# Turning 128 x 16 softmax maxima into rows: VectorE block transpositions in place of an identity matmul

## The diff under test

The identity matmul, the constant `ident`, the item in `smax` and the copy are gone. After the negated reduction VectorE turns four blocks of 32 x 32 from `negmax` (widened to 144 columns, columns 16 to 31 zeroed once) into `rows` (now 32 x 128), and the transfer takes the first 16 rows. A stage has one item less in the `smax` slots. In full chunks the negation is in the seventh period, behind the maxima of the next stage; the copy was at the start of the eighth.

```diff
-    BEFORE = MAXES + 1 + EARLY
-    ITEMS = MAXES + 2
+    BEFORE = MAXES + EARLY
+    ITEMS = MAXES + 1
...
-        negmax = rig.sb("negmax", [P, HG * QT])
+        negmax = rig.sb("negmax", [P, HG * QT + P])
         ones = rig.sb("ones", [P, DH])
-        ident = rig.sb("ident", [P, P])
...
-            rows = rig2.sb("rows", [HG * QT, P])
+            rows = rig2.sb("rows", [DH, P])
...
-                def send_rows(c, item):
-
-                    sp.wait_ge(smax_free, item + MSLOTS + 1)
+                def send_rows(c):
+
+                    sp.wait_ge(turned_done, (c + 1) * P // DH)
                     sp.dma_start(qbuf[c % 4][ROWS:AUG, :, :].bitcast(F32)
                                  .rearrange("o h (q t) -> o (h q) t", q=QT),
-                                 rows[:, :]).then_inc(rows_in, 16)
+                                 rows[0:HG * QT, :]).then_inc(rows_in, 16)
...
                 def negate(s, item):
 
                     dve.wait_ge(smax_free, item + MSLOTS + 1)
-                    dve.tensor_reduce(negmax[:, :].bitcast(F32R), part[:, :, :], AX_X, ALU.max,
-                                      negate=True).then_inc(negmax_done, 1)
-                    dve.wait_ge(negmax_done, s + 1)
-
-                def copy_rows(s, item, slot):
-
+                    dve.tensor_reduce(negmax[:, 0:HG * QT].bitcast(F32R), part[:, :, :], AX_X,
+                                      ALU.max, negate=True).then_inc(negmax_done, 1)
+                    dve.wait_ge(negmax_done, s + 2)
                     if s > 0:
                         dve.wait_ge(rows_in, s * 16)
-                    dve.wait_ge(smax_ready, item + 1)
-                    dve.tensor_copy(rows[:, :], smax[0:HG * QT, slot, 0:P])\
-                        .then_inc(smax_free, 1)
+                    for g in range(P // DH):
+                        tokens = slice(g * DH, (g + 1) * DH)
+                        dve.transpose(rows[:, tokens], negmax[tokens, 0:DH]).then_inc(turned_done, 1)
...
                     for p in range(PERIODS):
-                        if p == PERIODS - 1 and rest >= 1:
-                            copy_rows(c + 1, item + at, (item + at) % MSLOTS)
-                            at += 1
...
-                def transpose_max(s, item, slot):
-                    pe.wait_ge(negmax_done, s + 1)
-                    pe.wait_ge(smax_free, item + 1)
-                    pe.transpose(smax[0:HG * QT, slot, 0:P], negmax[:, :], ident[:, :]
-                                 ).then_inc(smax_ready, 1)
...
                     for p in range(PERIODS):
-                        if p == PERIODS - 1 and rest >= 1:
-                            transpose_max(c + 1, item + at, (item + at) % MSLOTS)
-                            at += 1
```

More of the change, by code:

```diff
@@ L208, in layer @@
         negmax_done = rig.sem("negmax_done")
+        turned_done = rig.sem("turned_done")
         rows_in = rig.sem("rows_in")
@@ L287, in first_item @@
                 return BEFORE
-            base = BEFORE + ITEMS - 1 + (c - 1) * ITEMS
+            base = BEFORE + (c - 1) * ITEMS + ITEMS - 1
             return base - EARLY if left(c) == 0 else base
-        def max_item(c):
-            pairs = (PERIODS - 1) * PER if left(c) >= 2 else REST
-            return first_item(c) + pairs + (c > 0)
         def den_item(c):
@@ L515, in load_first @@
                     elif n == 25:
-                        sp.dma_start(ident[:, :], ident_in[:, :]).then_inc(consts_in, 16)
-                    elif n == 26:
                         sp.dma_start(ones[:, :], ones_in[:, 0:DH]).then_inc(consts_in, 16)
-                def send_rows(c, item):
-                    sp.wait_ge(smax_free, item + MSLOTS + 1)
+                def send_rows(c):
+                    sp.wait_ge(turned_done, (c + 1) * P // DH)
                     sp.dma_start(qbuf[c % 4][ROWS:AUG, :, :].bitcast(F32)
                                  .rearrange("o h (q t) -> o (h q) t", q=QT),
-                                 rows[:, :]).then_inc(rows_in, 16)
+                                 rows[0:HG * QT, :]).then_inc(rows_in, 16)
                 def store_o(c):
@@ L572, in chunk @@
                     if left(c) >= 1:
-                        send_rows(c + 1, max_item(c))
+                        send_rows(c + 1)
                     if c == LAST - 2:
@@ L588, in _ @@
                     project_chunk(c)
-                send_rows(0, MAXES)
+                send_rows(0)
                 all_stored(CHUNKS - 1)
@@ L1019, in _ @@
                 dve.sem_inc(smax_free, MSLOTS)
+                dve.memset(negmax[:, HG * QT:DH], 0.0).then_inc(negmax_done, 1)
+                dve.wait_ge(negmax_done, 1)
                 for k in range(QKV):
@@ L1025, in _ @@
                     if k == QKV - 1:
-                        copy_rows(0, MAXES, MAXES % MSLOTS)
                         for x in range(4):
-                            reduce(MAXES + 1 + x, (MAXES + 1 + x) % MSLOTS, x)
+                            reduce(MAXES + x, (MAXES + x) % MSLOTS, x)
                     if k > 0:
@@ L1270, in last_chunk @@
                     pe.wait_ge(rms_ready, c + 1)
-                    pe.wait_ge(consts_in, 32)
+                    pe.wait_ge(consts_in, 16)
                     for k in range(QKV):
@@ L1283, in last_chunk @@
                                 pe.wait_ge(tile_free, c * QKV + BANKS)
-                            if k == QKV - 1 and kt == 0:
-                                transpose_max(0, MAXES, MAXES % MSLOTS)
-                            elif k == QKV - 1 and kt < 3:
+                            if k == QKV - 1 and 0 < kt < 3:
                                 for x in range(2 * kt - 2, 2 * kt):
-                                    scores(1, x, MAXES + 1 + x, (MAXES + 1 + x) % MSLOTS)
+                                    scores(1, x, MAXES + x, (MAXES + x) % MSLOTS)
                             elif kt < 3:
```

## What the kernel has to compute

```python
def _attention(x, Wq, Wk, Wv, Wo):          # B, L, D = 2, 2048, 512; H = 16; dh = 32
    q = (x @ Wq.T).reshape(B, L, H, dh)
    k = (x @ Wk.T).reshape(B, L, H, dh)
    v = (x @ Wv.T).reshape(B, L, H, dh)
    attn = jnp.einsum('blhd,bmhd->bhlm', q, k) / scale
    p = jax.nn.softmax(attn, axis=-1)
    o = jnp.einsum('bhlm,bmhd->blhd', p, v).reshape(B, L, D)
    return o @ Wo.T

def _L0_cond_ref(x, t, ...):
    x = x + _attention(_tc_rmsnorm(x, t, g1w, g1b, b1w, b1b), Wq, Wk, Wv, Wo)
    return x + _swiglu(_tc_rmsnorm(x, t, g2w, g2b, b2w, b2b), gate_w, hid_w, out_w)

x = x + _L0_cond_ref(x, cond_256, ...)
```

## Baseline

| | before |
|---|---|
| median of 3 | 3112.83 us (3104.39 to 3113.28) |
| profiled execution, its own time | 3110.71 us |
| span of the profile | 3108.9 us |
| PE busy | 3018.5 us (97%) |
| DVE busy | 2070.3 us (67%) |
| ACT busy | 1407.9 us (45%) |
| POOL busy | 1643.0 us (53%) |
| negated reduction, L899 | 32 times, median 220 ns |
| identity matmul, L1204 | 32 times, median 277 ns |
| copy to rows, L908 | 32 times, median 216 ns |

### Profiler output for the unedited kernel

One profiled execution on the slowest core, in us unless ns is written; L12 is line 12 of the kernel. 1 busy time (PEld: TensorE's weight loads), 2 busy tenths in 40 slices (PEclk: granted clock), 3 DMA queues, 4 the chain that ended last, 5 costly groups with the idle time before them and its releaser, 6 DMA issues.

```text
span 3108.9 us, 39196 instructions
## 1 busy us (share of the span) xinstructions
PE 3018.5 (97%) x14958; PEld 2031.3 (65%) x14958; DVE 2070.3 (67%) x2838; ACT 1407.9 (45%) x2509; POOL 1643.0 (53%) x813
## 2 busy tenths in 40 slices
PE   7999999999999999999999988899999999999999
PEld 5778555555555555555555544678888877888887
DVE  4557888889888898888988886633333365333333
ACT  3221567667666666766666664321111143111111
POOL 2000689989898998989989886311121121211110
PEclk9999999999999999999999998999999999999999
DMA  5474678888888888878888676100001130010001
GB/s 191 176 244 159 135 161 180 165 175 176 167 184 163 175 173 170 183 162 175 172 170 182 129 180 165 71 21 21 21 20 41 52 118 21 22 40 20 20 0 54
DMA packets 125681, 377.05 MB, mean 121 GB/s; under 512 B 11840, under 2 KB 29120, under 8 KB 98768
## 3 DMA queue, kind: packets, MB, share of 16 engines
q0 software_dynamic: 27648, 201.34, 32.1%
q1 hardware_dynamic: 97872, 173.57, 18.8%
HBM read 114.53 MB, written 58.72 MB: 56 GB/s over the span
## 4 chain that ended last, share of the span: by engine, by line
PE 90%; DVE 5%; ACT 3%; issue 1%; DMA 1%; SPq 0%; ACTq 0%; DVEq 0%
PE p_bank L1382 21%; PE p2a_smax L1197 16%; PE p2a_sT L1186 15%; PE p2a_o_ps L1215 15%; PE p_bank L1398 11%; PE p_tile L1151 8%; PE p_bank L1345 2%; PE p2a_smax L1226 2%; ACT p2a_prob L717 1%; DVE p3s_sq L1050 1%; DMA p_y<-in_xT 1%; ACT p3s_sq L732 0%; DVE p_h L1056 0%; DVE p_sum_sq L945 0%; DVE p_x_rms L950 0%
## 5 line engine op out<-in xcount | busy, mean ns | idle before, releaser
L893 DVE TENSOR_REDUCE p_part<-p2a_smax 128x1 f32<-128x512 f32 x2048 | 1247.8, 678 | 106.9 <-PE p2a_smax L1197 103.4
L717 ACT ACTIVATE p2a_prob<-p2a_sT 128x512 f32<-128x512 f32 x2048 | 1060.8, 603 | 489.7 <-PE p2a_sT L1186 469.4
L344 POOL TENSOR_TENSOR p2a_pair_sum<-p2a_prob 128x1024 f32<-128x1024 f32 x384 | 965.2, 2518 | 165.9 <-ACT p2a_prob L717 165.6
L1186 PE MATMUL p2a_sT<-p2a_qbuf,p2a_kbuf 97*128 97x512 f32 x2048 | 747.5, 406 | 9.8 <-ACT p2a_prob L717 9.8
L1197 PE MATMUL p2a_smax<-p2a_kbuf,p2a_qbuf 96*128 96x512 f32 x2048 | 753.9, 410 | 1.9 <-DVE p_part L893 1.5
L1197 PEld LDWEIGHTS p2a_smax<-p2a_kbuf,p2a_qbuf 96*128 96x128 f32 x2048 | 387.2, 189 | 273.3 <-DVE p_part L893 157.8
L1186 PEld LDWEIGHTS p2a_sT<-p2a_qbuf,p2a_kbuf 97*128 97x128 f32 x2048 | 388.6, 190 | 169.1 <-ACT p2a_prob L717 110.3
L1215 PE MATMUL p2a_o_ps<-p2a_prob,p2a_vbuf 128*32 128x512 f32 x4096 | 497.2, 603 | 0.0
L344 POOL TENSOR_TENSOR p2a_total<-p2a_prob 128x1024 f32<-128x1024 f32 x128 | 329.6, 2805 | 294.0 <-ACT p2a_prob L717 293.9
L1067 DVE TENSOR_TENSOR p_act_sb<-p_bank,p_act_sb 128x512 f32<-128x512 f32 x128 | 88.3, 690 | 520.6 <-ACT p_act_sb L762 520.6
L762 ACT ACTIVATE p_act_sb<-p_bank 128x512 f32<-128x512 f32 x128 | 76.6, 598 | 716.6 <-PE p_bank L1382 716.5
(11 more groups left out here) (102 smaller groups left out, 2895.1 us busy)
## 6 DMA issues: line engine op xcount, KB each, us to landing
p2a_total<-p2a_pair_sum POOLq DMA_DIRECT2D x192, 1024.0 KB, 7.4
qk_scr<-p_out_qk SPq DMA_DIRECT2D x128, 256.0 KB, 2.7
p2a_kbuf<-qk_scr SPq DMA_DIRECT2D x96, 256.0 KB, 11.2
p2a_qbuf<-qk_scr SPq DMA_DIRECT2D x96, 256.0 KB, 5.2
p_gu_raw<-in_w_blocks SPq DMA_DIRECT2D x16, 1024.0 KB, 5.0
p_xc<-in_xT SPq DMA_DIRECT2D x8, 1024.0 KB, 5.4
v_scr<-p_out_v SPq DMA_DIRECT2D x32, 256.0 KB, 2.0
p2a_vbuf<-v_scr SPq DMA_DIRECT2D x32, 256.0 KB, 12.0
```

Of the source, the lines that this page charges most:

```text
L344: pool.tensor_tensor(out, prob[:, at, heads, :], prob[:, at + 1, heads, :], ALU.add).then_inc(pair_added, 1)
L717: act.activation(prob[:, i % TILES, h, :], sT[:, s_bank(n), :], ACT.Exp, scale=SCALE).then_inc(exp_done, 1)
L893: dve.tensor_reduce(part[:, k // KC, k % KC:k % KC + 1], smax[:, slot, :], AX_X, ALU.max).then_inc(smax_free, 1)
L1186: pe.matmul(sT[:, s_bank(n), :], kbuf[c // CPB % 2][:, h, i * P:(i + 1) * P], qbuf[c % 4][:, h, :], start=True, stop=True).then_inc(sT_rea ...
```

## Forecast, written ahead of the run

TensorE was taken to pace the attention stages, with VectorE level in each second half. VectorE's net extra 0.26 to 0.46 us a stage, some 0.26 passing through 30 stages, adds 8 us to 3111: 3119 us, from 3106 to 3132.

## On the chip

Run time went up by 0.69%.

| | before | after |
|---|---|---|
| median of six runs | 3112.26 us (3104.39 to 3113.80) | 3132.73 us (3129.10 to 3135.45) |
| span of the profile | 3108.9 us | 3130.6 us |
| PE busy | 3018.5 us | 3029.1 us |
| DVE busy | 2070.3 us | 2090.2 us |
| idle time of PEld ahead of the score matmuls for maxima, put down to DVE | 157.8 us | 205.9 us |

The ratio of after to before is 1.0069, with a 95% interval from 1.0058 to 1.0080: 20.5 us slower on the medians. The granted clock is the same, 0.99 in both.

What follows compares the result with a forecast made beforehand.

Steps and rivals of the forecast that it cites:

- The direction of the sum: Whole kernel: net VectorE work added per attention stage makes it slower, 8 us on 3111 us.
- the place of the loss: Second half of each attention stage: extra VectorE work ahead of four maxima, the reciprocal and the last period's maxima.
- VectorE is level with TensorE late in a stage: Second half of each attention stage: one period lasts 5.82 us on TensorE, and VectorE needs 5.79 us.
- 0.10 to 0.15 us a transposition, 0.4 to 0.6 us for four: VectorE, behind the negation: time for the added 32 by 32 transpositions, estimated from the copy's 0.14 us and negation's 0.22.
- The share that passes through: Of VectorE's net extra 0.26 to 0.46 us per attention stage, some 0.26 us lengthens each of 30 stages.
- The identity matmul costs nearly nothing on TensorE: After the 16 value matmuls: exponentials begin 2.56 us later with the 277 ns matmul, 2.55 us without it.
- The strongest way to the other side: Per stage: removed matmul really holds TensorE 0.2 us, transpositions take only 60 ns each; 31 times 0.2 us back, 3106 us.

## Review

### Why the prediction was wrong

It forecast 3119 us, within 3106 to 3132, some 8 us slower than before; the kernel took 3132.73 us, 20.5 us slower. The direction of the sum and the place of the loss were right, the size was not; and its chances put a time within 0.3% of the old one (0.47) a little ahead of a slower one (0.43).

**The main cause.** Four transpositions of 32 x 32 hold VectorE for 0.83 us in every attention stage (1059.20 to 1060.03 us in the trace after), in a stretch of 12 us where VectorE has no idle time. Three of them hold it for 0.23 us each, because the next one reads another group of 32 partitions and starts only when the one before has ended; the last holds it for 0.14 us. With the transpositions left out, and all else of the change kept, the kernel took 3111.96 us; with one transposition of 128 x 32 in place of the four it took 3110.63 us; the kernel before took 3112 to 3113 us. The new order of slots, the moved addresses and the earlier transfer are all in the first of these kernels, and they cost nothing that can be measured.

**Where it stood: VectorE is level with TensorE late in a stage.** Right. The extra work sat on the path: the chain of waits of the changed kernel stays 8.2 us on VectorE in one stage, and the stage grew from 48.92 to 49.63 us. Moving the four transpositions behind four maxima and a reciprocal changed little (3131.32 us, a stage of 49.53 us): what counts is the sum of VectorE's work in the stretch, not the place.

**The term that was mis-sized: 0.10 to 0.15 us a transposition, 0.4 to 0.6 us for four.** This is the step that failed: four took 0.83 us. The estimate was taken from a copy that held VectorE for 0.14 us though it lasted 0.22 us. The single wide transposition behaves like that copy: the next instruction starts 0.13 us after it. The four small ones do not, because each reads another group of 32 partitions than the one before. They lasted 0.20 us and started 0.23 us apart. With all four reading the same 32 partitions, and their number, sizes, places and outputs as they were, the next maximum started 0.42 us after the first of them, inside the estimate, and the kernel took 3117.89 us, close to the forecast 3119. So about 15 us of the 20.5 us are this wait; the other 5 us are four instructions that do not wait. The Trainium skill has a rule for it, in "VectorE: DVE Perf Modes", section "Two Vector instructions with no wait between them": a VectorE instruction starts only when all earlier ones are finished if its input begins in another quadrant, a group of 32 partitions, than the last one read from the same memory, or its output in another than the last one written there. The trace agrees, down to the reciprocal behind the next four maxima (they read PSUM, it reads SBUF): it reads partitions from 0 on after the last transposition read from 96 on, and starts 0.03 us behind the end of the four maxima (1062.49 against 1060.03 + 2.43). In the kernel before it starts 0.08 us ahead of their end (1052.46 against 1050.06 + 2.48), and 0.08 us ahead again when the transpositions read from partition 0 alone.

**The share that passes through: some 0.26 us of a net 0.26 to 0.46.** Too low as well. VectorE got 0.82 us more at the negation and 0.13 us less where the copy had been, 0.69 us net; the stage grew by 0.71 us. Nothing was absorbed, and 0.45 us more a stage than forecast, 29 times, is 13 us, nearly all of the 13.7 us that the forecast was short. The other kernels give the same account. From the negation's start to the end of the last eight maxima VectorE takes 8.51 us in the kernel before and 0.70 us more in the changed one; it takes 0.17 us more with all four reading one group, 0.60 us more with the four moved later, and 1.06 us more with the four added to the old way. The stage is longer by 0.71, 0.18, 0.61 and 1.08 us. A late score matmul delays the transposed scores behind it in TensorE's order, ScalarE stands idle 0.86 us in the middle of its last eight exponentials, and the last transposed score waits for ScalarE.

**The identity matmul costs nearly nothing on TensorE.** Right. With matmul, slot, copy and transpositions all gone a stage took 48.87 us against 48.92 us, and the kernel 0.9991 times as long (0.9981 to 1.0001), although the matmul lasts 277 ns in the trace. By the timelines of the kernel before and of this one the sixteen value matmuls start at 1050.72 us and the first transposed score behind them at 1052.92 us, once with the identity matmul between them and once without. The copy's 0.14 us bought nothing either below that point: the next maximum then waited 0.17 us for TensorE. The kernel before stood at a floor of TensorE and ScalarE with VectorE just level, so VectorE's work could be made dearer there but not cheaper.

**The strongest way to the other side**, 3106 us with a matmul worth 0.2 us and transpositions of 60 ns, had both terms wrong. With the old way kept and four unread transpositions added the kernel took 3142.36 us, 9.6 us above the changed one, which looks like 0.3 us of TensorE's time a stage. But VectorE's own work explains 0.36 of the 0.37 us a stage between these two: 0.14 us are the copy, and most of the rest comes where operations behind the transpositions start later than in the changed kernel. No part of it is shown to be TensorE's time.

### What to carry to other kernels

Before work is moved from the busiest engine to the next one, look at the stretch where it lands: VectorE was 67% busy over the span, and yet had almost no idle time in the second half of each stage, so there every 0.1 us counted. A small operation costs what it keeps the next one from starting, not its own duration; the same values turned as one 128 x 32 instruction held VectorE 0.13 us, and as four on different partitions 0.83 us. A matmul that the chain of waits names, as it names the identity matmul of 277 ns in the kernel before, can still be worth nothing; compare the distance between two fixed events with and without it.

### What the runs showed of the hardware

- Back to back transpositions of 32 x 32 start 0.23 us apart when each reads another group of 32 partitions, and 0.09 to 0.14 us apart when all read the first group; their outputs went to partitions 0 to 31 both times.
- A transposition of 128 x 32 lasts 211 ns; one of 32 x 32 lasts 200 ns in the changed kernel and 157 ns at the median when all read one group.
- The output seems to matter too. When the four wrote to four different groups (the unread ones), the maximum behind them started only after the last had ended (1064.67 + 0.91 against 1065.61); when they wrote to partitions 0 to 31 it started before (1059.20 + 0.90 against 1060.03). No run separates this from the rest of that kernel.
